# Four stages of a layer (input's return, RMS norm, feed-forward, layer norm) made into one stage that runs over the batches

## The edit

The two norms' and the feed-forward part's work is written as small tasks of one batch, and each engine runs its tasks in a fixed order, written out for all steps without a loop; in step `n` the tasks work on different batches (`ahead` is the distance). The input is loaded in four pieces. GpSimd adds the attention's sum to the outer input and takes the fourth square; the RMS norm's sum of squares is taken by ScalarE's accumulator instead of VectorE's statistics; the copies after the transposes go from VectorE to ScalarE, the first one to a small buffer instead of `M.HT`; the products down have two buffers. The other callers of the norm keep it as it was.

```diff
-def ffn_phase(nc, M, I, tag, w_in, w_out):
...
+def ffn_fused_phase(nc, M, I, rows):
+    with Space(nc, "ff") as s:
         win = s.sb("win", [P, FF])
         wout = s.sb("wout", [P, NF, D])
+        pair = lambda n, shape: [s.sb(f"{n}{p}", shape) for p in range(2)]
+        stage_f, stage_g = pair("stage_f", [P, TPB, D]), pair("stage_g", [P, TPB, D])
+        ht = pair("ht", [P, S])
+        hid = pair("hid", [P, NF, S])
+        relu = s.sb("relu", [P, NF, S])
+        sq_f = s.sb("sq_f", [P, TPB, D])
+        eps_f, eps_g = s.sb("eps_f", [P, 1]), s.sb("eps_g", [P, 1])
+        sum_f, root_f, unit_f, root_g, unit_g, shift_g, mean, var, tmp = (pair(n, [P, TPB]) for n in (
+            "sum_f", "root_f", "unit_f", "root_g", "unit_g", "shift_g", "mean", "var", "tmp"))
+        stats = pair("stats", [P, TPB, 6])
         up = [s.ps(f"up{f}") for f in range(NF)]
+        down = [s.ps(f"down{p}") for p in range(2)]
+        turn_f, turn_g = s.ps("turn_f"), s.ps("turn_g")
+        (w_in, eps_set, f_summed, f_rooted, f_scaled, f_staged, f_turned, ht_copied, up_done, relu_done, squared, last_squared, down_done, summed, added,
+         chain, g_var, g_rooted, g_scaled, g_staged, g_turned, kept) = (s.sem(n) for n in (
+             "w_in", "eps_set", "f_summed", "f_rooted", "f_scaled", "f_staged", "f_turned", "ht_copied", "up_done", "relu_done", "squared", "last_squared",
+             "down_done", "summed", "added", "chain", "g_var", "g_rooted", "g_scaled", "g_staged", "g_turned", "kept"))
+        PIECES = 4
+        x_in = [s.sem(f"x_in{n}") for n in range(PIECES)]
+        rows_out = [s.sem(f"rows_out{p}") for p in range(2)]
         block = s.block()
+        ts = lambda b: slice(b * TPB, (b + 1) * TPB)
+        flat = lambda x: x.rearrange("p t d -> p (t d)")
+        def run(s0, *tasks):
+            for task, ahead in tasks:
+                if 0 <= s0 + ahead < B:
+                    task(s0 + ahead)
+        STEPS = range(-3, B + 4)
         @block.sync
         def _(sp):
+            x = I["x"].rearrange("b (t p) d -> p (b t) d", p=P)
+            size = NT // PIECES
+            sp.dma_start(win[:, :], I["W_fc"]).then_inc(w_in, 16)
+            sp.dma_start(wout[:, :, :], I["W_proj"].rearrange("(f p) d -> p f d", p=P)).then_inc(w_in, 16)
+            for n in range(PIECES):
+                sp.dma_start(M.X[:, n * size:(n + 1) * size, :], x[:, n * size:(n + 1) * size, :]).then_inc(x_in[n], 16)
+            to = rows.rearrange("(b t p) d -> b p t d", p=P, t=TPB)
+            for b in range(B):
+                sp.wait_ge(g_staged, b + 1)
+                sp.dma_start(to[b], stage_g[b % 2][:, :, :]).then_inc(rows_out[b % 2], 16)
+            for p in range(2):
+                sp.wait_ge(rows_out[p], 16 * (B // 2))
+        @block.gpsimd
+        def _(pool):
+            def sum_x(b):
+                pool.wait_ge(x_in[b * PIECES // B], 16)
+                nc.gpsimd.tensor_tensor(M.X[:, ts(b), :], M.X[:, ts(b), :], M.X1[:, ts(b), :], ALU.add).then_inc(summed, 1)
+            def square_last(b):
+                f = NF - 1
+                pool.wait_ge(relu_done, NF * b + f + 1)
+                if b >= 2:
+                    pool.wait_ge(down_done, b - 1)
+                nc.gpsimd.tensor_tensor(hid[b % 2][:, f, :], relu[:, f, :], relu[:, f, :], ALU.mult).then_inc(last_squared, 1)
+            for n in STEPS:
+                run(n, (sum_x, 1), (square_last, 0))
         @block.tensor
         def _(pe):
+            def lift(b):
+                pe.wait_ge(ht_copied, b + 1)
                 for f in range(NF):
+                    if b:
+                        pe.wait_ge(relu_done, NF * (b - 1) + f + 1)
+                    nc.tensor.matmul(up[f][:, :], win[:, f * P:(f + 1) * P], ht[b % 2][:, :], start=True, stop=True).then_inc(up_done, 1)
+            def turn_in(b):
+                pe.wait_ge(f_staged, b + 1)
+                if b:
+                    pe.wait_ge(ht_copied, b)
+                for j in range(TPB):
+                    last = nc.tensor.transpose(turn_f[:, j * P:(j + 1) * P], stage_f[b % 2][:, j, :], M.ident[:, :])
+                last.then_inc(f_turned, 1)
+            def turn_out(b):
+                pe.wait_ge(g_staged, b + 1)
+                if b:
+                    pe.wait_ge(kept, b)
+                for j in range(TPB):
+                    last = nc.tensor.transpose(turn_g[:, j * P:(j + 1) * P], stage_g[b % 2][:, j, :], M.ident[:, :])
+                last.then_inc(g_turned, 1)
+            def lower(b):
+                pe.wait_ge(squared, (NF - 1) * (b + 1))
+                pe.wait_ge(last_squared, b + 1)
+                if b >= 2:
+                    pe.wait_ge(added, b - 1)
                 for j in range(TPB):
                     for f in range(NF):
+                        last = nc.tensor.matmul(down[b % 2][:, j * P:(j + 1) * P], hid[b % 2][:, f, j * P:(j + 1) * P], wout[:, f, :],
                                                 start=(f == 0), stop=(f == NF - 1))
+                last.then_inc(down_done, 1)
+            pe.wait_ge(w_in, 32)
+            for n in STEPS:
+                run(n, (lift, 0), (turn_in, 1), (turn_out, -3), (lower, -1))
         @block.scalar
         def _(act):
+            def squares(b):
+                if b >= 2:
+                    act.wait_ge(f_rooted, b - 1)
+                for j in range(TPB):
+                    last = nc.scalar.activation(sq_f[:, j, :], M.X1[:, b * TPB + j, :], ACT.Square, accum_out=sum_f[b % 2][:, j:j + 1])
+                last.then_inc(f_summed, 1)
+                act.wait_ge(f_summed, b + 1)
+                if b >= 2:
+                    act.wait_ge(f_scaled, b - 1)
+                nc.scalar.activation(root_f[b % 2][:, :], sum_f[b % 2][:, :], ACT.Sqrt, bias=eps_f[:, :], scale=1.0 / D).then_inc(f_rooted, 1)
+            def scale_f(b):
+                act.wait_ge(f_scaled, b + 1)
+                if b >= 2:
+                    act.wait_ge(f_turned, b - 1)
+                for j in range(TPB):
+                    last = nc.scalar.activation(stage_f[b % 2][:, j, :], M.X1[:, b * TPB + j, :], ACT.Copy, scale=unit_f[b % 2][:, j:j + 1])
+                last.then_inc(f_staged, 1)
+            def copy_ht(b):
+                act.wait_ge(f_turned, b + 1)
+                if b >= 2:
+                    act.wait_ge(up_done, NF * (b - 1))
+                nc.scalar.activation(ht[b % 2][:, :], turn_f[:, :], ACT.Copy).then_inc(ht_copied, 1)
+            def clip(f):
+                def task(b):
+                    act.wait_ge(up_done, NF * b + f + 1)
+                    if b:
+                        if f < NF - 1:
+                            act.wait_ge(squared, (NF - 1) * (b - 1) + f + 1)
+                        else:
+                            act.wait_ge(last_squared, b)
+                    nc.scalar.activation(relu[:, f, :], up[f][:, :], ACT.Relu).then_inc(relu_done, 1)
+                return task
+            def root(b):
+                act.wait_ge(g_var, b + 1)
+                if b >= 2:
+                    act.wait_ge(g_scaled, b - 1)
+                nc.scalar.activation(root_g[b % 2][:, :], var[b % 2][:, :], ACT.Sqrt, bias=eps_g[:, :]).then_inc(g_rooted, 1)
+            def scale_g(b):
+                act.wait_ge(g_scaled, b + 1)
+                if b >= 2:
+                    act.wait_ge(g_turned, b - 1)
+                    act.wait_ge(rows_out[b % 2], 16 * (b // 2))
+                for j in range(TPB):
+                    last = nc.scalar.activation(stage_g[b % 2][:, j, :], M.X[:, b * TPB + j, :], ACT.Identity,
+                                                bias=shift_g[b % 2][:, j:j + 1], scale=unit_g[b % 2][:, j:j + 1])
+                last.then_inc(g_staged, 1)
+            def keep(b):
+                act.wait_ge(g_turned, b + 1)
+                nc.scalar.activation(M.HT[:, b, 1:1 + S], turn_g[:, :], ACT.Copy).then_inc(kept, 1)
+            act.wait_ge(eps_set, 2)
+            for n in STEPS:
+                run(n, (clip(0), 0), (squares, 3), (clip(1), 0), (root, -2), (clip(2), 0), (scale_f, 2), (clip(3), 0), (copy_ht, 1),
+                    (scale_g, -2), (keep, -3))
         @block.vector
         def _(dve):
+            tt, ts1 = nc.vector.tensor_tensor, nc.vector.tensor_scalar
+            links = [0]
+            def link(ins):
+                ins.then_inc(chain, 1)
+                links[0] += 1
+                dve.wait_ge(chain, links[0])
+            def add(b):
+                dve.wait_ge(down_done, b + 1)
+                dve.wait_ge(summed, b + 1)
+                x = M.X[:, ts(b), :]
+                tt(flat(x), down[b % 2][:, :], flat(x), ALU.add).then_inc(added, 1)
+            def measure(b):
+                p = b % 2
+                dve.wait_ge(added, b + 1)
+                for j in range(TPB):
+                    last = nc.vector.bn_stats(stats[p][:, j, :], M.X[:, b * TPB + j, :])
+                link(last)
```

(82 more changed lines are left out.)

## What the kernel has to compute

```python
EPS = 1e-06
def rms_norm(x):
    return x * jax.lax.rsqrt(jnp.mean(x * x, axis=-1, keepdims=True) + EPS)
...
    x = x + h                                   # x: the normed input; the sum is M.X1
    m = rms_norm(x)
    y = jnp.square(jax.nn.relu(m @ W_fc)) @ W_proj      # 128 -> 512 -> 128
    return x + y
...
x = x + _L0_attn_a_ref(_layernorm(x, axis=-1), ...)     # the outer x is the input, M.X
x = x + _L0_ffn_ref(_layernorm(x, axis=-1), ...)        # the layer norm in front of the experts
```

## Baseline

| | |
|---|---|
| time, median of 3 | 4464.26 us |
| profiled execution: its time, its span | 4467.24 us, 4465.5 us |
| whole span: TensorE, VectorE, ScalarE, GpSimd busy | 77%, 63%, 41%, 37% |
| return of the input, from 2407.6 us of the span | 18.4 us |
| first norm, from 2426.0 us | 51.2 us |
| feed-forward part, from 2477.2 us | 121.3 us |
| second norm, from 2598.5 to 2659.0 us | 60.4 us |
| granted TensorE clock, 2440 to 2460 us (first norm) | 0.50 |
| granted TensorE clock, 2520 to 2540 us (feed-forward) | 1.00 |
| TensorE, VectorE, ScalarE busy of the 20 us from 2520 us | 20.00, 12.13, 7.16 us |
| four transposes of a batch in a norm, at clock 0.50 | 1.12 us |

### Profiler output for the unedited kernel

One profiled execution on the slowest core, in us unless ns is written; L12 is line 12 of the kernel. 1 busy time (PEld: TensorE's weight loads), 2 busy tenths in 40 slices (PEclk: granted clock), 3 DMA queues, 4 the chain that ended last, 5 costly groups with the idle time before them and its releaser, 6 DMA issues. The chain is left out here.

```text
span 4465.5 us, 75494 instructions
## 1 busy us (share of the span) xinstructions
PE 3443.2 (77%) x22612; PEld 2720.3 (61%) x22612; DVE 2813.7 (63%) x5624; ACT 1830.4 (41%) x5603; POOL 1666.8 (37%) x1427
## 2 busy tenths in 40 slices
PE   3599999999999999999994953988434437439885
PEld 1388878887888888888884632765322225317663
DVE  5478877787878787788875546322079965464220
ACT  2355555555555556555552430322132232302221
POOL 0134333433334333343331000788614411006887
PEclk9799999999999999999997865888766659658887
DMA  1322223222222223222222012233400000122333
GB/s 48 85 68 68 63 66 76 68 64 64 68 73 69 64 63 77 66 68 63 71 66 55 5 41 83 40 41 41 69 3 0 0 6 0 39 85 36 40 41 36
DMA packets 512744, 231.98 MB, mean 52 GB/s; under 512 B 217857, under 2 KB 488193, under 8 KB 512386
## 3 DMA queue, kind: packets, MB, share of 16 engines
q1 hardware_dynamic: 467042, 193.79, 16.9%
q0 software_dynamic: 45056, 33.59, 5.8%
q10 hardware_dynamic: 288, 0.13, 0.0%
HBM read 149.57 MB, written 77.86 MB: 51 GB/s over the span
## 5 line engine op out<-in xcount | busy, mean ns | idle before, releaser
L866 POOL TENSOR_TENSOR gd_delta_d<-gd_decay_b,gd_end_decay 128x512 f32<-128x512 f32 x128 | 187.2, 1483 | 684.9 <-DVE gd_decay_b L984 684.9
L623 PE MATMUL gd_W<-gd_w_all,gd_ht 128*128 128x512 f32 x768 | 372.0, 608 | 25.5 <-POOL gd_ht L854 19.5
L861 POOL COPY gd_end_decay<-gd_decay 128x4 f32<-128x4 f32 x128 | 45.8, 358 | 713.3 <-DVE gd_beta_k L939 713.3
L611 PEld LDWEIGHTS gd_Y<-gd_inv,gd_neg_lt 128*128 128x128 f32 x2048 | 242.5, 193 | 85.5 <-DMA gd_inv<-inv_dram 72.3
L611 PE MATMUL gd_Y<-gd_inv,gd_neg_lt 128*128 128x128 f32 x2048 | 260.1, 281 | 35.2 <-DMA gd_inv<-inv_dram 33.8
L911 DVE COPY_PREDICATED gd_inv_t<-gd_mask_t,gd_Z 128x256 f32<-128x256 int32 x256 | 110.2, 431 | 276.8 <-PE gd_Z L614 274.7
L614 PE MATMUL gd_Z<-gd_inv_t,gd_y_s 128*128 128x64 f32 x2048 | 247.0, 274 | 2.5 <-DMA gd_inv_t<-inv_dram 1.6
L614 PEld LDWEIGHTS gd_Z<-gd_inv_t,gd_y_s 128*128 128x128 f32 x2048 | 240.3, 193 | 5.5 <-issue 3.1
L770 ACT ACTIVATE gd_q_s<-gd_W 128x512 f32<-128x512 f32 x128 | 76.3, 597 | 391.2 <-PE gd_W L623 391.2
L927 DVE TENSOR_TENSOR_SCAN gd_decay<-gd_alpha,gd_four_ident 128x512 f32<-128x512 f32 x128 | 227.4, 1815 | 0.5 <-DMA gd_alpha<-alpha_dram 0.4
L1445 POOL DMA_INDIRECT out_x<-moe2x_made,moe2x_token x128 | 211.3, 1650 | 41.3 <-issue 37.5
(11 more groups left out here) (436 smaller groups left out, 9690.5 us busy)
## 6 DMA issues: line engine op xcount, KB each, us to landing
gd_alpha<-alpha_dram SPq DMA_DIRECT2D x64, 512.0 KB, 3.7
neg_dram<-gd_neg_lt SPq DMA_DIRECT2D x128, 256.0 KB, 2.4
gd_inv<-inv_dram SPq DMA_DIRECT2D x64, 512.0 KB, 4.3
gd_inv_t<-inv_dram SPq DMA_DIRECT2D x64, 512.0 KB, 5.5
inv_dram<-gd_base_w SPq DMA_DIRECT2D x128, 64.0 KB, 2.6
moe_rows<-nm_stage SPq DMA_DIRECT2D x32, 256.0 KB, 2.3
gd_base_a<-neg_dram SPq DMA_DIRECT2D x64, 64.0 KB, 2.8
moe_acc<-m_X SPq DMA_DIRECT2D x1, 4096.0 KB
```

What stands on the lines that cost most here:

```text
L611: return lambda out, h: nc.tensor.matmul(out, lhsT[:, h, :], rhs_[:, h, :], start=True, stop=True)
L623: nc.tensor.matmul(bank[bank_of(name, g)][:, :], ht[:, :], w_all[:, n, g * 512:(g + 1) * 512], start=True, stop=True).then_inc(filled[bank ...
L866: tt(delta_d[g][:, :, :], delta[g][:, :, :], bc(end_decay[c % 2][:, g, :], P), ALU.mult).then_inc(made["delta_decayed"], 1)
```

## On the chip

The edit saved 2.4% of the run time.

The changed kernel takes 4355.28 us (median of four, 4351.24 to 4360.08) against 4464.85 for the kernel before: a ratio of 0.9755, 95% interval 0.9738 to 0.9772.

A forecast was written before the change was run, and what follows sets the result against it. ScalarE was taken to pace 16 steps of about 9.3 us, 149 us; with filling 12, draining 13 and barrier 2 the stretch takes 176 us instead of 251, a gain of 75: 4389 us, range 4370 to 4414.

The forecast's parts named there:

- The sum's form: New joined stage: 16 steps at the busiest engine's price, 149 us, plus filling 12, draining 13 and barrier 2: 176 us.
- the price of a batch: One step of the new stage: ScalarE paces, 8.8 us of work, about 9.3 us with its waits.
- The four clips and two copies: ScalarE's work per batch: four clips and two copies of 512 columns at 0.60 us each, 3.6 us.
- Both scalings of a batch: ScalarE's work per batch: two scalings at 1.65 us each, 3.3 us.
- The two roots: ScalarE's work per batch: two roots, about 0.6 us.
- The four squares: ScalarE's work per batch: four squares at about 0.31 us each, 1.25 us.
- Half a microsecond: ScalarE's step in the new stage: 8.8 us of work becomes about 9.3 us with its waits.
- The range of 8 to 9.5 us: TensorE's work per batch: 3.60 and 3.73 us plus two sets of four transposes, at most 1.1 us each.
- The ends: Around the 16 steps: filling 12 us (quarter load, three short steps, TensorE at half clock at first), draining 13, barrier 2.
- The way to the slower side: TensorE never gets full clock: step about 16.8 us, stage 296 us, kernel about 4509 us; given little, slower overall 0.04.

## Looking back

### Why the prediction was right in direction and wrong in size

**The main cause.** Four stages that each left most engines idle became one in which TensorE works without a gap. The stretch fell from 251.4 to 145.3 us. Put back one after the other, without barriers or loops, the same tasks take 208.5 us: running the two norms beside the products is worth 63 us. The other 43 us are what the version without overlap has already saved, and its trace shows where: 18.4 are the input's load, which no longer runs by itself (with ScalarE made to wait for the whole input, the changed kernel's stretch grows by 19.3 us); 18.6 lie in the second norm, 41.8 us instead of 60.4, whose scaling no longer waits for the statistics of all batches (it begins 4.0 us after the first of them, before 23.2 us); 6.0 lie in the feed-forward part, 115.3 instead of 121.3. The first norm, with its sum of squares moved to ScalarE, took as long as before when it stood alone (51.4 us against 51.2).

**The sum's form was right.** The prediction added a price per batch, 16 times, to the cost of filling and draining, and that is how the stage behaves.

**The step that failed is the price of a batch: 9.3 us was forecast, with ScalarE as the pacer; 7.88 was measured, with TensorE as the pacer.** Over 16 batches that is 23 us of the 31 by which the stretch was put too long (176 forecast, 145.3 measured). With 12 instead of 16 products down per batch, 0.90 us less of TensorE, the step falls to 6.99 us at first and then to 7.28 us, when ScalarE has lost its wait; with ScalarE's two copies moved to VectorE the step stays at 7.88. So TensorE paces, and ScalarE's price was mis-sized:

- The lengths of ScalarE's instructions were added up. In the trace an instruction starts before the one ahead of it ends: a clip of 512 columns lasts 0.58 us and the next instruction starts 0.48 us after it. The four clips and two copies cost 3.0 us in a step and not 3.6. Already before the change, four scalings recorded at a mean of 0.48 us each took 1.65 us together, less than four times 0.48.
- Both scalings of a batch were priced at 1.65 us, 3.3 together; they cost 2.7. The one without a bias takes 1.17 us from its start to the next instruction, the one with a bias 1.54; a single one takes 0.39 and 0.49 us.
- The two roots were priced at 0.6 us and cost 0.38 from start to start. The four squares, at 1.25, were right within 0.05.
- Half a microsecond was added for waits that ScalarE's own hand-overs would bring. The 0.50 us that it waits in a step is for TensorE, and goes when TensorE has less to do.

ScalarE's real load is 7.4 us, read off its busy stretch, and 7.28 where it paces. The Trainium skill's page "ScalarE: Activation LUTs" (section "What ACT_TABLE_LOAD costs") states that ACTIVATEs back to back overlap by about 93 ns, and that each pointer operand (a scale or a bias per partition) adds about 93 ns. The trace agrees with both: the overlap is 0.10 us, and the scaling with one pointer is 0.10 us shorter than the one with two. These two also differ in their function, Copy and Identity, which no run separates.

The range of 8 to 9.5 us that the prediction gave TensorE's work in a batch was too high as well, since the transposes were priced as they ran at a granted clock of 0.50, 1.1 us for four. In the new stage the granted clock is 1.00, and four of them take 0.44 us of TensorE.

**The ends were put too high:** 27 us for filling, draining and the barrier, against 7.7 us up to the first product and 12.2 behind the last whole step, 20 in all. The three short steps of the filling only cost ScalarE's 7 us, with nothing waiting for the load.

**The way to the slower side did not come about.** It had TensorE staying at half clock for the whole stage (0.50, the lower of its two levels, 1.2 GHz). The mean granted clock was 0.80 from 2410 to 2420 us, with TensorE busy for 8.5 of the 10 us, and 1.00 (2.4 GHz) from 2420 to 2530 us, where TensorE had no idle time. In the version with the parts one after the other the norms ran at 0.50 again, with TensorE busy 6.5 of 20 us in the first and 9.8 in the second, and the products at 1.00.

**What lies outside:** the forecast and the time differ by 34 us, of which 31 are in the stretch. The part ahead of it, which the change does not touch, was 6 us shorter in the profile after; it varies by as much from run to run. The part behind the stretch was 2.5 us shorter.

### What to carry to other kernels

Stages that fill different engines are worth running as one chain over the batches: here the price of a batch was then the load of the fullest engine, and the others' work was free up to it. To price an engine with many short instructions in a row, take the distance from start to start in the trace and not the recorded lengths, and take TensorE's prices at the clock that the new stage will have. Where two engines come out within some 10% of each other, name both; here TensorE had 7.88 us and ScalarE some 7.3, so taking 0.90 us from TensorE settled at a gain of 0.60 in a step, and taking about 1.0 us from ScalarE gained nothing in it. To learn which one paces, take work from each in turn: TensorE's busy time read full in either case.

### What the runs showed of the hardware

- The transposes beside the products ran at the full clock, four in 0.60 us as recorded, where they took 1.12 us in the norms at 0.50. In the same kernel the first four and the last four of the stage, where the mean granted clock of the 10 us around them was 0.67 and 0.68, took 1.09 us. Joining the stages therefore made the transposes cheaper too.
- With a quarter of the products down left out, TensorE's own step was 6.99 us, but the step settled at ScalarE's 7.28, and TensorE still read as busy for 19.94 of 20 us.
- ScalarE's own step of 7.28 us is less than the 7.38 read off its busy stretch when it still waited. The copy ahead of its wait ran 0.59 us to its end, while with no wait behind it the next instruction started after 0.47.
